# Attention and expert kernel: first iteration's score maxima in two halves of the queries, the last down products in thirds, and the first batch's gating moved into the last attention iteration

## The chip, the cores and the metric

One core of a Trainium2 chip runs the whole kernel. The metric is device time in microseconds (us) of one launch. Matrix products run on TensorE (PE in the profile), exponentials and other functions on ScalarE (ACT), element-wise work and reductions on VectorE (DVE), masks and copies on GpSimd (POOL); SyncE (SP) issues transfers.

## The reference

All data are float32; x has shape (2, 1024, 128): two batches of 1024 tokens.

```python
xn = _layernorm(x)
x = x + _L0_attn_ref(xn, ...) + _L0_ffn_ref(xn, ...)

# _L0_attn_ref: 16 heads of 8, no mask
q, k = _l2norm(q), _l2norm(k)
attn = softmax(g_scale * q @ k.T); out = attn @ v

# _L0_ffn_ref: 16 query heads over 4 key heads, rotary, causal; then 4 experts, 2 per token
x = x + _attention(_rmsnorm(x, g1), wq, wk, wv, wo)
x = x + _moe(_rmsnorm(x, g2), gate, w1, w2, w3)
# _moe: probs = softmax(xf @ gate); the top 2 weights, normalised, weigh the experts
#       h = silu(xf @ w1[e]) * (xf @ w3[e]); out = out + comb[:, e:e + 1] * (h @ w2[e])
```

## The kernel before

**Setup** (0 to about 50 us). Four chunks of 512 tokens are normalised, transposed and projected. Queries and keys are split into two parts of the precision that TensorE's fast float32 form keeps (`write_first_halves`, L672, on ScalarE; `write_second_cos_halves`, L875, and `write_second_rope_halves`, L869, on VectorE). GpSimd rotates (`rotate`), then clears and presets the second set of operand buffers: `clear_rows(1)` (L508, L509), a cast of the shift rows (L588) and a memset (L590).

**Eight iterations** (`ITERS`: two batches by four groups of four heads), each of 52 steps. A step is one score product (`score_step`, L1335) into one of two pairs of PSUM banks and one exponential on ScalarE (L726). Steps 0 to 31 are the unmasked cosine attention, in two halves of the queries; steps 32 to 37 the causal attention of the first half of the queries (tiles 0 to 3), steps 38 to 51 that of the second half. Two steps (for narrow blocks one) make a unit, whose value product (`value_unit`, L1354) follows some two steps later. After the last unit of a half VectorE copies the sums (`copy_sums`, L1009), TensorE transposes them and VectorE divides (job "out", L1302, L907, L910).

The exponentials of causal scores need the row maxima beforehand. They come from 18 "max" jobs an iteration (`MAX_JOBS`: two pairs of heads by nine fills; fills 4, 5 and 6 cover the query tiles 0 to 3 and parts of others): products of 33 rows (L1265) that VectorE reduces (L887 with the mask, L891 without). `shift_of_maxima` (L987 to L995) makes negated shifts of them in two parts, job "neg_max" transposes these (L1298) and copies them to `neg_max_t` (L974), and SyncE lays them as rows into the causal query operand (L471). In iterations 1 to 7 the first ten max jobs run in the iteration before; iteration 0 must do all 18 itself, at the steps of `FIRST_MAX_STEPS`.

Jobs hang on steps (`jobs_of`): in the order of steps TensorE issues score, jobs and value products (`fill_banks`), and VectorE empties the banks in the same order (`empty_banks`). Jobs take three PSUM banks in turn, so a job's fill waits until the bank that was filled three fills earlier has been read. Every engine works strictly in the order in which its instructions were written, SyncE's queue too. Jobs "rope" and "cos" transpose the operands of the next iteration, which SyncE lays out with 14 and 20 transfers (`lay_out_rope`, `lay_out_cos`, L420).

```python
for it in range(ITERS):
    if it < ITERS - 1:
        lay_out_rope(it + 1)
    ...
    sp.wait_ge(aux_read, fills_through("neg_max", it, 0))
    for h in range(GROUP):
        ...   # one transfer of two rows, L471
    if it < ITERS - 1:
        lay_out_cos(it + 1)
```

In iteration 7 jobs "att" and "wo" transpose and project the causal attention of the first batch (chunks 0 and 1, L1295) and sum the squares for the second normalisation.

**Experts** (from about 523 us). The root of the mean squares is taken on ScalarE, inverted on VectorE (L933), the tokens are normalised (L939), transposed (L1418) and copied with g2 as the factor (L737). Four chunks of 512 tokens by 12 blocks: two up products (`up`, L1425, L1426), Silu (L775), the gated product on VectorE (L1201); after three blocks `down` (L1440, 24 records) and `add_expert` (L1189). In chunks 0 and 1 the gating of a batch lies between blocks 1 and 5: `gate` (L1432), transposes (L1448), an exponential with a table load before and after it, comparing and ranking (21 small steps on VectorE). The four chunks of the output are stored one after the other (L480).

## Time and profile before

| | us |
|---|---|
| median of three runs (667.37 to 670.61) | 668.68 |
| the profiled execution | 668.55 |
| its span | 666.8 |
| TensorE busy, share of the span | 624.2, 94% |
| ScalarE busy | 465.0, 70% |
| VectorE busy | 377.3, 57% |
| GpSimd busy | 105.4, 16% |
| chain that ended last: TensorE, VectorE | 77%, 16% |

Busy time is the sum over an engine's instructions. In a timeline, a line gives the start, the time from the first start to the last end, engine, line of the kernel, operation, output and inputs with their shapes, the count of instructions put together, and in brackets how long the engine was idle before and what released it.
### The profile page before, as it was taken

Reading aid. Unit: us, or ns where it says so; the run is one execution under the profiler, and the core shown is the slowest. Engines: PE = TensorE matmul, PEld = TensorE weight load, DVE = VectorE, ACT = ScalarE, POOL = GpSimd, SP = SyncE. Lnnn points to the kernel's source line nnn. Section 1 sums busy time; section 2 is a strip of 40 time slices with the busy share of each in tenths; the row PEclk is TensorE's granted clock in tenths of the full one; section 3 lists DMA queues with packets and bytes.
Section 4 is the critical chain, followed back from the end, with each engine's and each line's share of the span. In section 5 each row is a group of like instructions: output and inputs, shape, how many; then the busy total and the mean of one; then the engine's idle time right before and its main releaser. Section 6 shows DMA issues by size and latency. Waiting matters only on the chain.

```text
span 666.8 us, 11655 instructions
## 1 busy us (share of the span) xinstructions
PE 624.2 (94%) x4222; PEld 289.9 (43%) x4222; DVE 377.3 (57%) x1094; ACT 465.0 (70%) x531; POOL 105.4 (16%) x257
## 2 busy tenths in 40 slices
PE   7878889999999999999999999999999899999996
PEld 6555333333333343333333333343333456565664
DVE  6897875564655556556555554655552366533433
ACT  1567768888898888889889888988988634422221
POOL 4584002102100310210021021022001310000000
PEclk9889999999999999999999999999999999999999
DMA  3002213113031220407222040221000000000000
GB/s 89 1 6 43 36 19 61 26 24 57 11 49 22 45 39 11 65 5 186 34 34 49 3 64 13 37 43 25 1 3 1 1 0 1 17 0 17 1 16 16
DMA packets 17527, 19.52 MB, mean 29 GB/s; under 512 B 6720, under 2 KB 14144, under 8 KB 17472
## 3 DMA queue, kind: packets, MB, share of 16 engines
q1 hardware_dynamic: 15072, 18.50, 15.6%
q8 instruction: 34, 0.56, 0.4%
q10 hardware_dynamic: 2400, 0.30, 0.3%
q14 instruction: 21, 0.17, 0.1%
HBM read 3.84 MB, written 1.05 MB: 7 GB/s over the span
## 4 chain that ended last, share of the span: by engine, by line
PE 77%; DVE 16%; issue 3%; ACT 2%; DMA 1%; SPq 0%; POOL 0%; DVEq 0%; ACTq 0%; POOLq 0%
PE ps L1354 28%; PE ps L1335 19%; PE ps L1440 7%; PE ps L1265 6%; PE ps L1425 5%; PE ps L1426 5%; PE ps L1302 3%; DVE neg_piece L891 3%; DVE masked_scores L887 3%; DVE out_t L1009 2%; PE ps L1288 1%; ACT probs L726 1%; PE ps L1284 1%; DVE probs L1201 1%; DVE xn L825 1%
## 5 line engine op out<-in xcount | busy, mean ns | idle before, releaser
L726 ACT ACTIVATE probs<-ps 128x1024 f32<-128x1024 f32 (+2 forms) x416 | 393.7, 991 | 73.9 <-PE ps L1335 68.3
L887 DVE CUSTOM_DVE_ANT_0 masked_scores<-ps,mask_q 128x384 bf16<-128x384 f32 (+3 forms) x256 | 111.6, 487 | 67.9 <-PE ps L1265 67.5
L1354 PE MATMUL ps<-probs,v_cos_pad 128*32 128x512 f32 x1024 | 136.4, 605 | 0.0
L1335 PE MATMUL ps<-q_cos_t,k_cos_t 64*128 64x512 f32 x512 | 121.2, 472 | 1.4 <-ACT probs L726 1.4
L601 POOL TENSOR_SCALAR_AFFINE_SELECT probs<-probs 128x512 f32<-128x512 f32 x64 | 40.5, 638 | 404.9 <-ACT probs L726 404.9
L1335 PEld LDWEIGHTS ps<-q_cos_t,k_cos_t 64*128 64x128 f32 x512 | 47.7, 184 | 116.8 <-ACT probs L726 75.1
L891 DVE TENSOR_REDUCE neg_piece<-ps 128x1 f32<-128x512 f32 x128 | 82.1, 684 | 20.0 <-PE ps L1265 20.0
L775 ACT ACTIVATE probs<-ps 128x512 f32<-128x512 f32 x48 | 28.5, 596 | 79.3 <-PE ps L1426 71.7
L1265 PE MATMUL ps<-k_causal_t,q_causal_t 33*128 33x512 f32 (+3 forms) x384 | 63.9, 370 | 18.5 <-DVE neg_piece L891 10.6
L1354 PE MATMUL ps<-probs,v_causal_pad 128*32 128x512 f32 (+3 forms) x768 | 78.5, 496 | 0.3 <-POOL probs L601 0.3
L1335 PE MATMUL ps<-q_causal_t,k_causal_t 64*128 64x512 f32 (+3 forms) x384 | 72.4, 404 | 3.9 <-ACT probs L726 2.3
L1201 DVE TENSOR_TENSOR probs<-probs,ps 128x512 f32<-128x512 f32 x48 | 32.9, 686 | 63.5 <-ACT probs L775 59.0
L1335 PEld LDWEIGHTS ps<-q_causal_t,k_causal_t 64*128 64x128 f32 x384 | 34.5, 184 | 76.9 <-issue 43.5
L1425 PE MATMUL ps<-probs,parts_cos 128*128 128x512 f32 x96 | 49.5, 598 | 0.2
L1265 PEld LDWEIGHTS ps<-k_causal_t,q_causal_t 33*128 33x128 f32 x384 | 34.9, 186 | 32.7 <-DVE neg_piece L891 18.4
L1440 PEld LDWEIGHTS ps<-parts_rope,probs 128*128 128x128 f32 x384 | 44.5, 192 | 10.6 <-DVE probs L1201 10.6
L1426 PE MATMUL ps<-probs,parts_cos 128*128 128x512 f32 x96 | 49.0, 592 | 0.0
L1440 PE MATMUL ps<-parts_rope,probs 128*128 128x128 f32 x384 | 45.9, 276 | 2.1 <-DVE probs L1201 2.0
L1009 DVE COPY out_t<-ps 128x512 f32<-128x512 f32 x32 | 22.1, 690 | 34.1 <-PE ps L1354 34.1
L1354 PEld LDWEIGHTS ps<-probs,v_cos_pad 128*32 128x32 f32 x1024 | 20.1, 108 | 34.2 <-issue 25.6
L907 DVE RECIPROCAL recip<-ps 128x16 f32<-128x16 f32 x32 | 8.2, 258 | 43.2 <-PE ps L1302 43.2
L1426 PEld LDWEIGHTS ps<-probs,parts_cos 128*128 128x128 f32 x96 | 18.2, 190 | 23.0 <-issue 23.0
(153 smaller groups left out, 468.6 us busy)
## 6 DMA issues: line engine op xcount, KB each, us to landing
q_causal_t<-parts_t_rope SPq DMA_DIRECT2D x64, 64.0 KB
q_cos_t<-parts_t_cos SPq DMA_DIRECT2D x56, 64.0 KB
k_cos_t<-parts_t_cos SPq DMA_DIRECT2D x28, 64.0 KB
k_cos_t<-parts_t_cos SPq DMA_DIRECT2D x56, 32.0 KB
parts_cos<-in_w SPq DMA_DIRECT2D x2, 768.0 KB, 5.5
x_tok<-in_x SPq DMA_DIRECT2D x4, 256.0 KB, 4.1
k_causal_t<-parts_t_rope SPq DMA_DIRECT2D x16, 64.0 KB
k_causal_t<-parts_t_rope SPq DMA_DIRECT2D x32, 32.0 KB
```

Source lines behind the costliest of these rows:

```text
L601: pool.affine_select(out=triangle, in_=triangle, compare_op=ALU.is_ge, fill=0.0, base=0, pattern=[[0, GROUP], [1, P]], channel_multiplier= ...
L726: act.activation(step_probs(n), step_scores(n), ACT.Exp).then_inc(probs_ready, 1)
L887: ins = dve.tensor_tensor_reduce(out=masked_scores[:, head % 2, at:at + keys], in0=scores, in1=mask_q[:, BANK - keys:BANK], scale=-1.0, sc ...
L891: ins = dve.tensor_reduce(to, scores, AX.X, ALU.max, negate=True)
L1009: dve.tensor_copy(out_t[:, half * BANK:(half + 1) * BANK], acc).then_inc(sums_copied, 1)
L1201: dve.tensor_tensor(hidden[e % 2][:, h, :], gated[k % 2], ps[:, 2 + k % 2, :], ALU.mult)\
L1265: ins = pe.matmul(aux(m + i)[:, at - keys:at], rounded(q_causal_t[it % 2][rows, pair, t * P:(t + 1) * P]), rounded(k_causal_t[it % 2][rows ...
L1335: ins = pe.matmul(slot(n)[:, i, at:at + width], rounded(keys[:, j * P:(j + 1) * P]), rounded(queries[:, q0:q0 + width]), start=True, stop= ...
L1354: ins = pe.matmul(acc[32 * h:32 * h + 32, lo:], v, unit_probs(n)[:, h, lo:], start=j == 0, stop=True, skip_group_check=True)
L1425: pe.matmul(ps[:, k % 2, :], w_1[:, e, h * P:(h + 1) * P], tokens, start=True, stop=True)
L1426: pe.matmul(ps[:, 2 + k % 2, :], w_3[:, e, h * P:(h + 1) * P], tokens, start=True, stop=True)\
L1440: ins = pe.matmul(ps[:, 4 + e % 2, t * DIM:(t + 1) * DIM], hidden[e % 2][:, h, t * P:(t + 1) * P], w_2[:, e * HT + h, :], start=h == 0, st ...
```

## The change

- **Maxima of iteration 0 by halves.** `FIRST_MAX_JOBS` puts the six jobs of fills 4, 5, 6 first (steps 6 to 14) and the other twelve at steps 16 to 33; two "neg_max" jobs, at steps 17 and 35; shifts and their rows are made for one half of the queries at a time, with 8 transfers of one row of 512 each, before and after the layout of the next cosine operands. The score of step 32 waits for the first half's rows, that of step 38 (`HALF_1_STEP`) for the second half's. The first ten max jobs of iteration 1 move to `FIRST_EARLY_STEPS`.
- **Setup.** The memsets of the second buffers move to the beginning of GpSimd's program, the cast waits for all split halves; the warm-up products at steps 3 and 4 go.
- **Gating of the first batch in iteration 7.** Output projections at steps 6 and 23; then Newton's iteration on VectorE in place of the root on ScalarE, the normalisation, the transposes of the expert inputs (steps 28, 30), gate products (34), logits (39), exponential (43) and ranking (46). The second batch's root is by Newton as well; five table loads go.
- **Start of the experts.** The first two up products come around the last output's transposes. Expert inputs and logits lie in other buffers.
- **Last down products by thirds.** The last expert's down products run block by block of the hidden dimension into four banks, each tile is summed by itself, and the last chunk is stored in two transfers.

```diff
+FIRST_MAX_JOBS = (tuple(n for n, (pair, fill) in enumerate(MAX_JOBS) if fill in (4, 5, 6)),
+                  tuple(n for n, (pair, fill) in enumerate(MAX_JOBS) if fill not in (4, 5, 6)))
+FIRST_MAX_STEPS = ((6, 8, 9, 11, 12, 14), (16, 18, 19, 21, 22, 24, 25, 26, 28, 29, 31, 33))
+FIRST_EARLY_STEPS = (36, 38, 40, 42, 43, 45, 46, 48, 49, 51)
+HALF_1_STEP = COS_STEPS + 6
...
-        out += [(step, 0, ("max", 0, n)) for n, step in enumerate(FIRST_MAX_STEPS)]
-        out += [(24, 0, ("out", 0, 0)), (29, 0, ("neg_max", 0, 0)), (12, 0, ("rope", 1, 0)), (15, 0, ("rope", 1, 1))]
-        out += [(step, 0, ("cos", 1, n)) for n, step in enumerate((28, 30))]
+        for half in range(2):
+            out += [(step, 0, ("max", 0, n)) for n, step in zip(FIRST_MAX_JOBS[half], FIRST_MAX_STEPS[half])]
+        out += [(17, 0, ("neg_max", 0, 0)), (35, 0, ("neg_max", 0, 1)), (24, 0, ("out", 0, 0))]
+        out += [(13, 0, ("rope", 1, 0)), (15, 0, ("rope", 1, 1)), (27, 0, ("cos", 1, 0)), (30, 0, ("cos", 1, 1))]
...
-        out += [(3, 0, ("att", it, 0)), (4, 0, ("att", it, 1)), (28, 0, ("wo", it, 0)), (32, 0, ("wo", it, 1))]
+        out += [(3, 0, ("att", it, 0)), (4, 0, ("att", it, 1)), (6, 0, ("wo", it, 0)), (23, 0, ("wo", it, 1))]
+        out += [(28, 0, ("xf", it, 0)), (30, 0, ("xf", it, 1)), (34, 0, ("gate", it, 0)), (39, 0, ("logits", it, 0))]
...
+LOGIT_EXPS_STEP, GATING_STEP = ITERS * STEPS - 9, ITERS * STEPS - 6
...
+            def lay_out_first_shifts(half):
+                sp.wait_ge(aux_read, fills_through("neg_max", 0, half))
+                for h in range(GROUP):
+                    for s in range(HALVES):
+                        row = (h % 2) * HEAD_ROWS + SHIFT_ROW + s
+                        first = 2 * SEQ_TILES * h + SEQ_TILES * s + CT * half
+                        sp.dma_start(q_causal_t[0][row:row + 1, h // 2, half * BANK:(half + 1) * BANK],
+                                     neg_max_t[first:first + CT, :]).then_inc(neg_max_laid, 16)
...
+                if it == 0:
+                    lay_out_first_shifts(0)
+                    lay_out_cos(1)
+                    lay_out_first_shifts(1)
+                    continue
                 sp.wait_ge(aux_read, fills_through("neg_max", it, 0))
...
             clear_rows(0)
+            clear_rows(1)
+            pool.memset(k_cos_t[1][:, :, :], 1.0).then_inc(rows_cleared, 1)
...
-            clear_rows(1)
+            pool.wait_ge(cos_halves, CHUNKS)
+            pool.wait_ge(rope_halves, CHUNKS)
             pool.wait_ge(cos_shift_steps, 9)
             pool.tensor_copy(rounded(q_cos_t[1][:, :, :]), rest_of_q[:, :].unsqueeze(2).to_broadcast([P, 2, SEQ]))\
                 .then_inc(rows_cleared, 1)
-            pool.memset(k_cos_t[1][:, :, :], 1.0).then_inc(rows_cleared, 1)
...
             for n in range(ITERS * STEPS):
+                if n == LOGIT_EXPS_STEP:
+                    exponentials_of_logits(0)
...
             def invert_rms(b):
                 tiles = slice(b * SEQ_TILES, (b + 1) * SEQ_TILES)
-                dve.wait_ge(gating_done["rms"], b + 1)
-                dve.reciprocal(s_var[:, tiles], sum_sq[:, tiles]).then_inc(gating_done["rms_inverse"], 1)
-                dve.wait_ge(gating_done["rms_inverse"], b + 1)
+                dve.wait_ge(gating_done["mean_squares"], b + 1)
+                mean, inverse, rest = sum_sq[:, tiles], s_var[:, tiles], s_diff[:, tiles]
+                link_rms(dve.tensor_scalar(inverse.bitcast(mybir.dt.int32), mean.bitcast(mybir.dt.int32), -0.5, ROOT_BITS,
+                                           ALU.mult, ALU.add))
+                for _ in range(4):
+                    link_rms(dve.tensor_tensor(rest, inverse, inverse, ALU.mult))
+                    link_rms(dve.tensor_tensor(rest, rest, mean, ALU.mult))
+                    link_rms(dve.tensor_scalar(rest, rest, -0.5, 1.5, ALU.mult, ALU.add))
+                    link_rms(dve.tensor_tensor(inverse, inverse, rest, ALU.mult))
...
                     if a == 1:
                         mean_squares(0)
+                        invert_rms(0)
+                        normalise_f(0)
+                        normalise_f(1)
+                elif kind == "xf":
+                    dve.wait_ge(aux_filled, m + 1)
+                    dve.tensor_scalar(xf_t[:, a * CHUNK:(a + 1) * CHUNK], aux(m), g2_col[:, :], None, ALU.mult)\
+                       .then_inc(aux_read, 1)
...
+                if n == GATING_STEP:
+                    compare(0)
+                    rank(0, 0, 6)
+                    weigh(0)
...
+                elif kind == "xf":
+                    pe.wait_ge(gating_done["normalised"], a + 1)
...
                 if n % STEPS == COS_STEPS:
-                    pe.wait_ge(neg_max_laid, (it + 1) * LAID["neg_max"])
+                    pe.wait_ge(neg_max_laid, neg_max_through(shifts_of(it) if it else 1))
+                if n == HALF_1_STEP:
+                    pe.wait_ge(neg_max_laid, neg_max_through(2))
...
+                elif n == END:
+                    pe.wait_ge(probs_ready, ITERS * STEPS)
+                    pe.wait_ge(expert_weights_landed, 48)
+                    pe.wait_ge(aux_read, fills_through("xf", ITERS - 1, 1))
+                    up(0, 0)
...
+            def last_down():
+                c, e = CHUNKS - 1, EXPERTS - 1
+                pe.wait_ge(experts_done["outputs_summed"], c * EXPERTS + (e + 1))
+                for h in range(HT):
+                    pe.wait_ge(experts_done["hidden"], c * (EXPERTS * HT) + (e * HT + max(h, 1) + 3))
+                    for t in range(CT):
+                        ins = pe.matmul(ps[:, last_banks[t], t * DIM:(t + 1) * DIM],
+                                        hidden[e % 2][:, h, t * P:(t + 1) * P], w_2[:, e * HT + h, :],
+                                        start=h == 0, stop=h == HT - 1, skip_group_check=True)
+                        if h == HT - 1:
+                            ins.then_inc(experts_done["last_tiles"], 1)
```

## Rows read from the trace of the kernel before

**Rows 1.** windows of iterations 0, 1: us, busy PE, PEld, DVE, ACT, POOL (instructions), PEclk, DMA

```profile
47.00:104.00 57.00, 49.90 (x341) 22.75 (x344) 45.66 (x112) 41.69 (x47) 11.50 (x10) 0.98 0.22 36
104.00:161.00 57.00, 54.65 (x414) 20.89 (x415) 32.03 (x100) 48.96 (x52) 7.78 (x25) 1.00 0.22 35
...
62.00:99.90 37.90, 32.59 (x233) 12.40 (x229) 29.91 (x93) 26.04 (x27) 0.00 (x0) 1.00 0.15 24
```

**Rows 2.** chain of waits around the first causal score of iteration 0: start us, us, what

```profile
97.88 1.95 DMA q_causal_t<-neg_max_t
99.88 0.50 PE ps L1335 x2
```

**Rows 3.** timeline of SyncE's queue: start us, us, engine line, transfer, count

```profile
4.31 0.43 SPq L413 DMA_DIRECT2D g_col<-in_g_scale  x1
...
95.80 2.69 SPq L471 DMA_DIRECT2D q_causal_t<-neg_max_t  x4
98.60 1.94 SPq L420 DMA_DIRECT2D k_cos_t<-parts_t_cos  x3
...
110.26 1.17 SPq L420 DMA_DIRECT2D q_cos_t<-parts_t_cos  x2
```

**Rows 4.** timeline of the setup and iteration 0's first steps; in brackets idle before, releaser

```profile
18.97 1.55 POOL L549 TENSOR_TENSOR probs<-probs,cos_t 128x640 f32<-128x640 f32 x1 [9.82 <-DVE probs L836]
...
53.49 2.60 POOL L588 CAST q_cos_t<-rest_of_q 128x2048 fp32r<-128x2048 f32 x1
54.26 2.91 DVE L875 TENSOR_TENSOR parts_cos<-probs,parts_cos 128x1024 fp32r<-128x1024 f32 x1
...
57.21 1.03 ACT L726 ACTIVATE probs<-ps 128x1024 f32<-128x1024 f32 x1 [2.20 <-DVE parts_cos L875]
...
59.21 1.23 DVE L875 TENSOR_TENSOR parts_cos<-probs,parts_cos 128x1024 fp32r<-128x1024 f32 x1 [1.30 <-ACT parts_cos L672]
```

**Rows 5.** timeline of TensorE, scores of steps 30 and 38 of iteration 0

```profile
96.38 0.50 PE L1335 MATMUL ps<-q_cos_t,k_cos_t 64*128 64x512 f32 x2
...
105.88 0.50 PE L1335 MATMUL ps<-q_causal_t,k_causal_t 64*128 64x512 f32 x2
```

**Rows 6.** timeline of TensorE, the projections of chunks 2 and 3

```profile
28.70 4.76 PE L1236 MATMUL ps<-w_qk,probs 128*128 128x416 f32 x8 [2.10 <-DVE probs L836]
...
37.01 3.06 PE L1236 MATMUL ps<-w_qk,probs 128*128 128x416 f32 x8 [0.69 <-DVE probs L836]
```

**Rows 7.** window, TensorE only, within these projections: us, busy (records), granted clock, DMA share, GB/s

```profile
30.00:30.50 0.50, 0.50 (x2) 0.50 0.00 0
```

**Rows 8.** timeline of VectorE in iteration 7 and in the ranking of the experts

```profile
491.49 0.26 DVE L907 RECIPROCAL recip<-ps 128x16 f32<-128x16 f32 x1 [0.16 <-PE ps L1302]
...
501.70 0.69 DVE L965 TENSOR_TENSOR xn<-xn,ps 128x512 f32<-128x512 f32 x1 [2.58 <-PE ps L1295]
...
544.07 0.17 DVE L1135 TENSOR_TENSOR g_rank<-g_rank,g_cmp 128x8 f32<-128x8 f32 x1
544.28 0.17 DVE L1134 TENSOR_TENSOR g_rank<-g_rank,g_cmp 128x8 f32<-128x8 f32 x1
```

**Rows 9.** timeline of TensorE from iteration 7 to the first down products' end

```profile
495.37 0.50 PE L1335 MATMUL ps<-q_cos_t,k_cos_t 64*128 64x512 f32 x2
495.80 1.16 PE L1295 MATMUL ps<-w_o,parts_rope 128*128 128x128 f32 x8
...
500.08 0.50 PE L1335 MATMUL ps<-q_causal_t,k_causal_t 64*128 64x512 f32 x2
...
523.02 0.42 PE L1354 MATMUL ps<-probs,v_causal_pad 128*32 128x128 f32 x8 [0.30 <-POOL probs L601]
...
540.64 1.02 PE L1425 MATMUL ps<-probs,parts_cos 128*128 128x512 f32 x2
```

**Rows 10.** timeline of the last down products and the last sums

```profile
659.99 2.94 PE L1440 MATMUL ps<-parts_rope,probs 128*128 128x128 f32 x24 [1.41 <-DVE probs L1201]
...
662.98 1.13 DVE L1189 SCALAR_TENSOR_TENSOR x_tok<-ps,comb,x_tok 128x128 f32<-128x128 f32 x4 [2.00 <-PE ps L1440]
```

More of the change, by code:

```diff
@@ L33 @@
 BANK = 512
+ROOT_BITS = float(0x5F3759DF)
 HALVES = 2
@@ L474, in _ @@
                     lay_out_cos(it + 1)
-            for c in range(CHUNKS):
+            for c in range(CHUNKS - 1):
                 b, t0 = divmod(c * CT, SEQ_TILES)
@@ L481, in _ @@
                   .then_inc(experts_done["stored"], 16)
-            sp.wait_ge(experts_done["stored"], 16 * CHUNKS)
+            for t in range(TILES - CT, TILES, 2):
+                b, t0 = divmod(t, SEQ_TILES)
+                dst = out[b, t0 * P:(t0 + 2) * P, :].rearrange("(t p) d -> p t d", p=P)
+                sp.wait_ge(experts_done["last_tiles_summed"], t + 2 - (TILES - CT))
+                sp.dma_start(dst, x_tok[:, t * DIM:(t + 2) * DIM].rearrange("p (t d) -> p t d", t=2))\
+                  .then_inc(experts_done["stored"], 16)
+            sp.wait_ge(experts_done["stored"], 16 * (CHUNKS + 1))
         @block.gpsimd
@@ L778, in _ @@
                         copy_xf(3)
-                    if c < BATCH and k == 1:
-                        copy_logits(c)
+                    if c == 0 and k == 1:
+                        copy_attention(2)
+                        copy_attention(3)
+                    if c == 1 and k == 1:
+                        copy_logits(1)
         @block.vector
@@ L1110, in tiles_of, with subtract_greatest @@
                 return slice(b * SEQ_TILES, (b + 1) * SEQ_TILES)
[L1112 to L1114 removed]
+            def subtract_greatest(b, bank):
+                logits_ps = bank.rearrange("p (t c n) -> p c t n", t=CT, c=CHUNKS)[:, 2 * b:2 * b + 2, :, 0:EXPERTS]
                 g_max = g_cmp[:, 0, tiles_of(b)]
@@ L1180, in add_expert @@
             def add_expert(c, e):
-                dve.wait_ge(experts_done["down_products"], c * EXPERTS + (e + 3))
+                last = (c, e) == (CHUNKS - 1, EXPERTS - 1)
+                if not last:
+                    dve.wait_ge(experts_done["down_products"], c * EXPERTS + (e + 3))
                 if e == 0:
@@ L1188, in add_expert @@
                     at = (c * CT + t) * EXPERTS + e
+                    if last:
+                        dve.wait_ge(experts_done["last_tiles"], t + 1)
+                    bank = last_banks[t] if last else 4 + e % 2
                     ins = dve.scalar_tensor_tensor(
-                        out=acc_t, in0=ps[:, 4 + e % 2, t * DIM:(t + 1) * DIM], scalar=comb[:, at:at + 1], in1=acc_t,
+                        out=acc_t, in0=ps[:, bank, t * DIM:(t + 1) * DIM], scalar=comb[:, at:at + 1], in1=acc_t,
                         op0=ALU.mult, op1=ALU.add)
-                ins.then_inc(experts_done["outputs_summed"], 1)
+                    if last:
+                        ins.then_inc(experts_done["last_tiles_summed"], 1)
+                if not last:
+                    ins.then_inc(experts_done["outputs_summed"], 1)
+            dve.wait_ge(buffers_cleared, 9)
+            for n in range(END + 1):
+                if n == GATING_STEP:
+                    compare(0)
+                    rank(0, 0, 6)
+                    weigh(0)
+                for job in JOBS_AT.get((n, 0), []):
+                    empty_banks(job)
+                for unit in UNITS_AT.get(n, []):
+                    if unit % UNITS_AN_ITERATION in LAST_OF_HALF:
+                        copy_sums(unit)
+                for job in JOBS_AT.get((n, 1), []):
+                    empty_banks(job)
             for c in range(CHUNKS):
@@ L1281, in fill_banks @@
                     pe.wait_ge(rest_landed, 32)
+                elif kind == "xf":
+                    pe.wait_ge(gating_done["normalised"], a + 1)
+                elif kind == "gate":
+                    pe.wait_ge(aux_read, fills_through("xf", it, 1))
+                elif kind == "logits":
+                    pe.wait_ge(aux_read, fills_through("gate", it, 0))
                 if kind == "cos":
@@ L1296, in fill_banks @@
                                         start=True, stop=True)
+                elif kind == "xf":
+                    for t in range(CT):
+                        ins = pe.transpose(aux(m)[:, t * P:(t + 1) * P], f_stage[a][:, t * DIM:(t + 1) * DIM], ident[:, :])
+                elif kind == "gate":
+                    for c in range(2):
+                        ins = pe.matmul(aux(m)[32 * c:32 * c + 32, :], w_gate[:, :], xf_t[:, c * CHUNK:(c + 1) * CHUNK],
+                                        start=True, stop=True, skip_group_check=True)
+                elif kind == "logits":
+                    for t in range(CT):
+                        ins = pe.transpose(aux(m)[:, t * P:(t + 1) * P], logits_of_batch[0][:, t * P:(t + 1) * P], ident[:, :])
                 elif kind == "neg_max":
@@ L1390, in _, with up @@
             pe.wait_ge(buffers_cleared, 9)
+            def up(c, k):
+                e, h = divmod(k, HT)
+                tokens = xf_t[:, c * CHUNK:(c + 1) * CHUNK]
+                pe.wait_ge(experts_done["hidden"], c * (EXPERTS * HT) + k + 1)
+                pe.matmul(ps[:, k % 2, :], w_1[:, e, h * P:(h + 1) * P], tokens, start=True, stop=True)
+                pe.matmul(ps[:, 2 + k % 2, :], w_3[:, e, h * P:(h + 1) * P], tokens, start=True, stop=True)\
+                  .then_inc(experts_done["up_products"], 1)
             for n in range(END + 1):
@@ L1486, in _ @@
                     up(c + 1, 0)
-                down(c, EXPERTS - 1)
+                    down(c, EXPERTS - 1)
+            last_down()
 def kernel(**inputs):
```

178 lines of the change are left out of this document (76 added, 102 removed).

## The prediction

> **What bounds the kernel now.** I read the busy time by stretch first. In iteration 1, which stands for 1 to 7, TensorE works 54.65 of 57.0 us, ScalarE 48.96 and VectorE 32.03: TensorE sets the pace. In iteration 0 it works 49.90, and VectorE 45.66; between 62.0 and 99.9, where all 18 maxima of that iteration are squeezed in, TensorE is idle for 37.90 - 32.59 = 5.3 us [rows 1]. The chain of waits shows the last 0.75 us of it: the first causal score waits for the transfer that lays out the shift rows [rows 2]. Third, the queue of SyncE: what the change splits and reorders is issued there, one transfer after another: 4 of 8 KB in 2.69 us (0.67 each), and the 20 of the next cosine operands, back to back from 98.60 to 110.26 + 1.17 = 111.43, that is 12.83 us (0.58 to 0.65 each) [rows 3]. Last I read the start of iteration 0, the last iteration and the end.
>
> **Start of iteration 0: 1.5 us saved.** VectorE's second cosine halves took 2.91 us at 54.26, beside a 2.60 us cast of GpSimd, and 1.23 us at 59.21 without one; the exponential waited 2.20 us for the first of them [rows 4]. The change delays that cast until all halves are written and moves three memsets into the 9.82 us in which GpSimd waits before its first rotation [rows 4], so they cost nothing. Saved: 2.91 - 1.23 = 1.7; ScalarE then has its own writes in the way, I take 1.5. The two dropped warm-ups (steps 3, 4) stand beside ScalarE's chain: nothing.
>
> **Maxima of iteration 0: 3.4 us by step 30.** 18 jobs go from steps 6 to 27 to steps 6 to 33. Of the 5.3 us idle, 0.75 is the shift wait; of the other 4.5 I let 1.8 remain, because pairs on neighbouring steps (8 and 9, 18 and 19, 25 and 26, 28 and 29) still find VectorE at the head before: 2.7 saved. Two jobs that stood ahead of step 30 now follow it: 0.7. Step 30, at 96.38 [rows 5], comes at 96.38 - 1.5 - 2.7 - 0.7 = 91.5. Bounds: all waits gone, 89.7; none gone, 94.2.
>
> **The new wait: step 38.** The maxima of the second half of the queries now end at step 33, and their rows have to lie in place at step 38, not 32. But SyncE takes its work in the order written: the 8 transfers of half 0 (free, step 17 to 32), the whole cosine layout of iteration 1, and only then the 8 transfers of half 1. The layout waits for the cosine transposes at step 30. Before, the copy ended some 1.9 us after step 30 (98.26; the queue went on at 98.60, [rows 3]); so it starts at 91.5 + 1.9 = 93.4, ends 12.8 later at 106.2, and the 8 shift transfers at 0.67 take 5.4: 111.6. The landing takes 1.4: the last of four ended its issue at 95.80 + 2.69 = 98.49, and the score followed at 99.88 [rows 2, 3]. So step 38 begins at 113.0; before, at 105.88 [rows 5]. Behind the waiting score stand all of TensorE's work, and through it ScalarE and VectorE. TensorE would arrive at about 105.88 - 4.9 - 0.75 = 100.2 (the jobs between are as many as before), so it idles 12.8 us. Loss at step 38: 113.0 - 105.88 = 7.1, all savings so far inside it. Whatever is saved ahead of step 30 is worth its full amount, whatever lies between 30 and 38 nothing.
>
> The price of a 2 KB transfer is not in the trace. Bounds: 0.43, a single small load [rows 3], which gives 1.9 less; above, 0.67. I take 0.67, since the 8 KB rows of the same pair of tensors are the nearest, and 64 KB ones cost no more. If bytes counted, 2 KB would cost 0.17, the eight 1.3, and the sum below would be 4 us lower. The Trainium skill ("DMA: Bandwidth & Descriptors", Rules for kernel authors) says to merge small transfers because below 64 KB one pays mostly overhead; by that rule the 16 instead of 4 are dear, and the trace agrees.
>
> **Clock.** After 2.10 us without work at 26.6 to 28.7, the granted clock was 0.50 (1.2 GHz, the lower of the two levels), and the next eight projections took 4.76 us instead of 3.06 [rows 6, 7]. After 12.8 us it will be low as well: 1.7 by those rows, and part of it stands beside ScalarE; I take 1.5 (bounds 0 and 1.8). Three more maxima follow step 38: 0.3 each on TensorE, half hidden, 0.4. Iteration 0: 7.1 + 1.5 + 0.4 = **+9.0**.
>
> **Iteration 7.** Both output projections (1.1 each) come ahead of step 24 instead of at 28 and 32, so step 28 would be at 495.37 + 2.2 = 497.6 [rows 9]. VectorE has the last maximum and its shift behind it before 491.49, now 1.1 later: 492.4. Then the second projection's sum: three passes of 0.69 and a small one, 2.3; Newton's root, 1 + 4 x 4 = 17 dependent operations on 128x8 at the pitch of the ranking (544.07 to 544.28), 0.207 each, 3.5; two normalisations, 1.3: 499.5 [rows 8]. Only behind that do two read-outs of step 24 (about 0.55 each, 0.26 of it the reciprocal of [rows 8]) and the copy of the negated maxima (0.3) follow: 500.1, 500.6, 500.9. The transposes at step 28 use the bank that the first of these read-outs frees, so TensorE waits from 498.0 to 500.1: 2.1 us, with the value products behind it. The shift rows: 500.9 + 2.7 + 1.4 = 505.0; step 32 would be reached at 504.7, and starts at 505.0 instead of 500.08: +4.9. The second projection is no longer there: +3.8. The gate products (1.05) and the logits' transposes hide behind ScalarE, which ends the waits of steps 36 to 41, for all but 0.5: **+4.3**. Bounds: +1 (no waits) and +6.5 (the clock falls in the 2.1 us too, as it did after 2.10, and the roots run at 0.25).
>
> **Start of the experts.** From the end of the last value products (523.02 + 0.42 = 523.44) to the end of the first down products (540.64) it took 17.2 us [rows 9]. Now TensorE needs only four up products of 1.72, the last output's transposes 0.6, two attention transposes 1.04, two projections 1.85 and the down products 2.7: 13.1, and nothing waits, as the expert inputs are long copied: -4.1. Later in that chunk 0.7 of waits for VectorE (the weights' 21 small steps) go: -0.7. Five table loads fewer on ScalarE lie beside TensorE's work. The second batch's root, 3.5 us on VectorE, fits between two hidden products, as ScalarE's two loads did. **-4.8** (bounds -3.5 and -5.5).
>
> **The end.** The last down products started at 659.99, 1.4 us after the last up products, took 2.94, and then came 1.13 us of sums [rows 10]. Two thirds now run while the last product is gated; the last third (8 of 24 records, 0.95) ends at about 661.4, the sums, four in a row behind those of expert 2, at 662.05 instead of 664.11: 2.06; half as many bytes in the last store: 0.15, an estimate. **-2.2** (bounds -1.5, -2.9).
>
> **Sum.** 9.0 + 4.3 - 4.8 - 2.2 = +6.3. The profiled execution took 668.55 (span 666.8, 1.75 around it), 0.13 under the median of the three runs; 668.55 + 6.3 = 674.8.
>
> **The rivals.** (1) *The queue holds nobody up*: faster. The place is SyncE between steps 30 and 38: 6.8 us remain from the copy at 93.4 to step 38 at 100.2; less 1.4 for landing, 5.4 us for 28 issues. Below 0.19 us each there is no wait, step 38 comes 5.7 us earlier than before instead of 7.1 later, the clock stays up, and the sum is -5.7 + 0.4 + 4.3 - 4.8 - 2.2 = -8.0: 660.5. Against it: 0.58 to 0.67 in every row of that queue, up to eight in a row; for it: 0.43 of a lone load. [...] Chance 0.08.
> (2) *Cheaper than I price it, no change*: transfers at 0.43 (-1.9), no loss by the clock (-1.5), iteration 7 with half its waits (-1.5): 669.9. For it: a bank or a read-out may come earlier than my steps. 0.18.
> (3) *Iteration 7 as expensive as its bound*, the clock falling there too: 674.8 + 2.2 = 677, and with step 30 at 94.2, 679.7. 0.08.
> (4) *The gating isn't ready in time* and the experts start late: each us late counts in full. Its steps (34, 39, 43, 46 of 52) lie so far ahead of the end that I give it no chance of its own.
>
> **Numbers.** The forecast has 0.66, its own range 672 to 679. A difference under 0.5% (3.3 us) can't be told from none here. Faster 0.08 (rival 1), same 0.18 (rival 2), slower 0.66 + 0.08 = 0.74. The range reaches from rival 2 to rival 3: 669.0 to 680.0; outside stand rival 1 and tails of 2 and 3, 0.15.
>
> **What would show it.** In the profile after: the chain of waits goes through SyncE's queue, from the cosine layout through 8 shift issues, to the score at step 38, with some 12 us of idle TensorE around 100 to 113 and a granted clock of 0.5 behind it; the halves at 54.3 in 1.2 to 1.5 us; no wait at step 32 of iteration 0; in iteration 7 a wait of about 2 us for VectorE's read-out at the expert inputs' transposes; no gap between value products and up products; the last sums ending 2 us sooner after the last up products. I am wrong if step 38 starts before 108, or if the 28 issues take less than 15 us together.

## The result and the profile after

The changed kernel takes 680.15 us (median of four runs, 678.25 to 681.22) against 668.58 for the kernel before, run beside it: 1.0163 times as long, interval 1.0127 to 1.0199. It is slower, as forecast, and by more: 11 us instead of 6.3. The profiled execution took 679.41 (before 668.55), its span is 677.7 (before 666.8). The forecast was 674.8 with a range of its own of 672 to 679, the stated range 669.0 to 680.0: the profiled time lies near the upper end, the median just above it. One of the twelve runs of e9 below ran at a granted clock of 0.55 throughout and took 972.96 us; it is left out of what is said of e9. What follows is read from the two traces.

The page's busy times of the kernel after, to be held against the table of before:

```profile
PE 624.7 (92%) x4199; PEld 288.3 (43%) x4199; DVE 384.8 (57%) x1133; ACT 455.8 (67%) x516; POOL 104.6 (15%) x257
```

TensorE works as long as before (624.2) while the span grew by 10.9: by these sums the loss is time in which TensorE waited. Its list of waits (line, what it waited for, us in total, times, the longest) has one at its head that took 0.8 in the kernel before, and another, new one of 1.9 further down:

```profile
PE ps L1432 <- DMA q_causal_t<-neg_max_t: 12.1, 1, 12.1
...
PE ps L1385 <- DVE att_causal L954: 1.9, 1, 1.9
```

How far each point of the kernel lies behind the same point of the kernel before, in the two profiled executions:

| start or end of | before | after | behind | step of the prediction: forecast | measured |
|---|---|---|---|---|---|
| step 6 | 62.19 | 64.20 | +2.01 | start of iteration 0: -1.5 | +2.0 |
| step 30 | 96.38 | 95.28 | -1.10 | steps 6 to 30: -3.4 | -3.1 |
| step 38 | 105.88 | 116.63 | +10.75 | steps 30 to 38: +12.0 | +11.9 |
| iteration 1 | 121.27 | 134.56 | +13.29 | steps 38 to 51: +1.9 | +2.5 |
| iteration 7 | 464.53 | 477.61 | +13.08 | iterations 1 to 6: 0 | -0.2 |
| last value products, end | 523.44 | 541.65 | +18.21 | iteration 7: +4.3 | +5.1 |
| up products of chunk 1, start | 565.94 | 579.21 | +13.27 | start of the experts: -4.8 | -4.9 |
| span | 666.8 | 677.7 | +10.9 | the end: -2.2 | -2.4 |

All steps but the first lie within 0.8 us of their forecast. The first is off by 3.5, and has the wrong sign.

**The wait at step 38.** SyncE's queue in the kernel after (start, us from first start to last end, transfers), first line and last two, against the cosine layout of [rows 3]:

```profile
97.18 1.94 SPq L451 DMA_DIRECT2D k_cos_t<-parts_t_cos  x3
...
108.85 1.17 SPq L451 DMA_DIRECT2D q_cos_t<-parts_t_cos  x2
110.06 5.39 SPq L496 DMA_DIRECT2D q_causal_t<-neg_max_t  x8
```

and TensorE's timeline there:

```profile
103.85 0.66 PE L1398 MATMUL ps<-ident,out_t 128*128 128x128 f32 x4
116.63 0.79 PE L1432 MATMUL ps<-q_causal_t,k_causal_t 64*128 64x512 f32 x2 [12.13 <-DMA q_causal_t<-neg_max_t]
...
117.78 1.50 PE L1451 MATMUL ps<-probs,v_causal_pad 128*32 128x384 f32 x8
```

The layout holds the queue from 97.18 to 110.02, 12.84 us; only then do the eight transfers of 2 KB follow, 5.39 for all eight; the score starts 1.18 after that, when the last has landed. It is the chain that the prediction wrote down. Behind the wait the granted clock is 0.50, the level of 1.2 GHz, and the score takes 0.79 instead of 0.50. From windows on the kernel after (us, busy time of each engine with its instructions, granted clock, DMA share, GB/s):

```profile
116.70:117.20 0.50, 0.50 (x2) 0.43 (x4) 0.00 (x0) 0.00 (x0) 0.00 (x0) 0.50 0.00 0
121.00:123.00 2.00, 1.62 (x21) 0.61 (x10) 1.77 (x4) 2.00 (x4) 0.00 (x0) 1.00 0.00 0
```

**Iteration 7.** Timeline of the kernel after, VectorE:

```profile
507.81 0.17 DVE L987 TENSOR_SCALAR s_var<-s_mean 128x8 int32<-128x8 int32 x1
...
511.27 1.29 DVE L996 TENSOR_TENSOR parts_cos<-xn,s_var 128x512 f32<-128x512 f32 x2
512.48 0.25 DVE L951 RECIPROCAL recip<-ps 128x16 f32<-128x16 f32 x1
512.76 0.29 DVE L954 TENSOR_TENSOR att_causal<-ps,recip 128x128 f32<-128x128 f32 x1
```

and TensorE:

```profile
510.67 0.50 PE L1432 MATMUL ps<-q_cos_t,k_cos_t 64*128 64x512 f32 x2
513.11 1.11 PE L1385 MATMUL ps<-ident,parts_cos 128*128 128x128 f32 x4 [1.94 <-DVE att_causal L954]
...
514.88 1.72 PE L1451 MATMUL ps<-probs,v_cos_pad 128*32 128x512 f32 x8
```

Newton's 17 operations take 511.27 - 507.81 = 3.46, the read-outs of the "out" job follow the normalisation, and the transposes at step 28 wait 1.94 for the first of them. The clock falls there too: the four transposes take 1.11 (0.66 at full clock), the value product 1.72 (1.06).

**Start.** VectorE's first statistics and GpSimd's memsets in the kernel after:

```profile
6.47 0.17 DVE L853 SCALAR_TENSOR_TENSOR s_var<-s_diff,s_var 128x8 f32<-128x8 f32 x1
6.68 1.75 DVE L854 TENSOR_SCALAR s_mean<-s_mean 128x8 f32<-128x8 f32 x1
...
8.72 0.17 DVE L858 TENSOR_TENSOR roots<-roots,s_var 128x8 f32<-128x8 f32 x1
8.92 0.43 DVE L859 TENSOR_SCALAR roots<-roots 128x8 f32<-128x8 f32 x1
...
16.72 0.17 DVE L854 TENSOR_SCALAR s_mean<-s_mean 128x8 f32<-128x8 f32 x1
```

```profile
6.59 1.81 POOL L560 MEMSET q_causal_t<- 128x2048 f32 x1
8.34 0.99 POOL L561 MEMSET k_causal_t<- 128x1024 f32 x1
9.27 1.83 POOL L565 MEMSET k_cos_t<- 128x2048 f32 x1
```

A TENSOR_SCALAR on 128x8 that takes 0.17 in the second batch (16.72) takes 1.75 here and ends at 8.43, 0.03 after the memset that began just before it; the next one, at 8.92, ends at 9.35, again 0.02 after a memset (9.33). TENSOR_TENSOR between them keeps its 0.17. The scales come 2.01 later (10.97 against 8.96; 0.2 of it because the second half of the tokens was ready 0.2 later in this execution), the warm-ups run out before the first tokens are there, and the first projections run at the low clock, 4.27 instead of 2.96:

```profile
12.43 0.66 PE L1306 MATMUL ps<-ident,xn 128*128 128x128 f32 x4 [2.18 <-DVE xn L869]
...
15.28 4.27 PE L1316 MATMUL ps<-w_qk,probs 128*128 128x416 f32 x8
```

At the first second halves the delay is 2.83 (57.09 against 54.26). They take 1.22 instead of the 2.91 of [rows 4], so 1.69 comes back, as forecast. Then the value product ahead of step 6 runs at the low clock after an idle 1.97, 1.94 instead of 1.07. 2.83 - 1.69 + 0.87 = 2.01, the whole of the first row of the table.

### The profile page after: what moved, and what is told of

It reads as the page before. It is cut to its first block, busy times and chain, and to the rows that moved or that the text cites. A ratio compares the mean times of both kernels' runs of the same rounds, so it can differ in the third digit from the quotient of the medians.

```text
span 677.7 us, 11649 instructions
## 1 busy us (share of the span) xinstructions
PE 624.7 (92%) x4199; PEld 288.3 (43%) x4199; DVE 384.8 (57%) x1133; ACT 455.8 (67%) x516; POOL 104.6 (15%) x257
## 4 chain that ended last, share of the span: by engine, by line
PE 77%; DVE 15%; SPq 2%; issue 2%; ACT 2%; DMA 1%; POOL 0%; DVEq 0%; ACTq 0%; POOLq 0%
PE ps L1451 27%; PE ps L1432 19%; PE ps L1345 6%; PE ps L1542 6%; PE ps L1493 5%; PE ps L1494 5%; PE ps L1398 2%; DVE neg_piece L935 2%; DVE masked_scores L931 2%; SPq L451 2%; DVE out_t L1085 2%; PE ps L1374 1%; PE ps L1370 1%; ACT probs L788 1%; DVE xn L869 1%
## 5 line engine op out<-in xcount | busy, mean ns | idle before, releaser
L1451 PE MATMUL ps<-probs,v_cos_pad 128*32 128x512 f32 x1024 | 137.9, 611 | 0.0
L1493 PE MATMUL ps<-parts_cos 128*128 128x512 f32 x96 | 49.6, 598 | 0.2
L1494 PE MATMUL ps<-parts_cos 128*128 128x512 f32 x96 | 49.0, 592 | 0.0
L1542 PEld LDWEIGHTS ps<-parts_rope,probs 128*128 128x128 f32 x360 | 41.9, 192 | 8.2 <-DVE probs L1281 7.6
L1542 PE MATMUL ps<-parts_rope,probs 128*128 128x128 f32 x360 | 42.8, 275 | 0.4 <-DVE probs L1281 0.3
L1494 PEld LDWEIGHTS ps<-parts_cos 128*128 128x128 f32 x96 | 18.2, 190 | 23.0 <-issue 23.0
```

What stands on the lines that cost most here:

```text
L1451: ins = pe.matmul(acc[32 * h:32 * h + 32, lo:], v, unit_probs(n)[:, h, lo:], start=j == 0, stop=True, skip_group_check=True)
L1493: pe.matmul(ps[:, k % 2, :], w_1[:, e, h * P:(h + 1) * P], tokens, start=True, stop=True)
L1494: pe.matmul(ps[:, 2 + k % 2, :], w_3[:, e, h * P:(h + 1) * P], tokens, start=True, stop=True)\
L1542: ins = pe.matmul(ps[:, 4 + e % 2, t * DIM:(t + 1) * DIM], hidden[e % 2][:, h, t * P:(t + 1) * P], w_2[:, e * HT + h, :], start=h == 0, st ...
```

## The experiments

The expectations say "theory" for the chain above. Each experiment changes the kernel after, if nothing else is said.

**e1: the second half's shift rows ahead of the cosine layout.**

```diff
                     lay_out_first_shifts(0)
-                    lay_out_cos(1)
                     lay_out_first_shifts(1)
+                    lay_out_cos(1)
```

> The changed kernel, but SyncE issues the 8 transfers of the second half's shift rows before the layout of the next cosine operands, not behind it. If the order in that queue is what holds step 38 (theory): the copy of the negated maxima ends at about 102.2, 8 issues of 0.67 end at 107.6, landing 1.2, step 38 at 108.8 instead of 116.6, TensorE idle some 4.3 us instead of 12.1; the layout then ends at about 120.5 and lands before iteration 1 needs it, so 7.8 us are won: 671.6 beside 679.4 for the profiled run of the changed kernel. Rival: the layout is wanted just as urgently, and the wait only moves to the first score of iteration 1: step 38 early, but the total won is 3 us or less, 676 or more.

Measured: 672.12 (ten runs), ratio to before 1.0048 (1.0024 to 1.0073), profiled 671.25: 8.2 less than the kernel after by the profiled executions, 8.0 by the medians. TensorE's timeline:

```profile
103.74 0.66 PE L1398 MATMUL ps<-ident,out_t 128*128 128x128 f32 x4
108.16 0.79 PE L1432 MATMUL ps<-q_causal_t,k_causal_t 64*128 64x512 f32 x2 [3.77 <-DMA q_causal_t<-neg_max_t]
```

Step 38 comes at 108.16 instead of 116.63, and the layout, now from 107.17 to 120.35, makes nothing wait. The order of the queue alone is worth 8.2 us of the 11. A wait of 3.77 is left, for eight issues behind maxima that end at step 33 and a transposition at step 35. And the kernel is still slower than the one before: the order alone does not decide the sign.

**e2: the three memsets back behind the rotations.**

```diff
             clear_rows(0)
-            clear_rows(1)
-            pool.memset(k_cos_t[1][:, :, :], 1.0).then_inc(rows_cleared, 1)
...
+            clear_rows(1)
+            pool.memset(k_cos_t[1][:, :, :], 1.0).then_inc(rows_cleared, 1)
             pool.wait_ge(cos_halves, CHUNKS)
```

> The changed kernel with GpSimd's three memsets of the second buffers behind the last rotation again, as before; the cast still waits for the halves. Theory: the early memsets hold up VectorE's small TENSOR_SCALAR steps of the first statistics (1.75 us for one that takes 0.17), and with them the whole setup. Then that step takes 0.25 or less, the first projections run at a granted clock of 1.0 (2.96 us instead of 4.27), step 6 comes at about 61.5 instead of 64.2, everything behind it 2.7 us earlier: 676.7. Rival 1: the delay comes from the tokens landing later or is chance, the step stays slow or step 6 stays at 64: 679.4. Rival 2: late memsets slow the second cosine halves instead (2.9 us each instead of 1.22): 678 to 681.

Measured: 677.54 (four runs), ratio 1.0132 (1.0085 to 1.018), 2.6 less than the kernel after by the medians, but the two intervals overlap, so the time alone shows nothing; what follows is from the trace. Step 6 comes at 62.66, 1.5 earlier, where 61.5 was expected. VectorE and GpSimd:

```profile
6.76 0.38 DVE L854 TENSOR_SCALAR s_mean<-s_mean 128x8 f32<-128x8 f32 x1
6.85 0.31 DVE L856 TENSOR_SCALAR roots<-s_var 128x8 f32<-128x8 f32 x1
```

```profile
6.59 0.52 POOL L564 MEMSET choose<- 128x512 f32 x1
```

The 1.75 are gone. What is left of the delay is the same thing on a small scale: the statistics reach this point 0.17 us after the next, short memset has begun, and wait for its end. The first halves took 1.22 beside the memset that now runs there, so it is the cast that they must be kept from. The clock fell in the setup as well (first projections 4.06), and the halves start at 55.39, still 1.13 behind the kernel before: the missing microsecond at step 6. It did not fall in iteration 7 behind a wait of 1.95; that iteration takes 62.86 instead of 64.04, so the fall costs 1.2 there.

**e3: the two dropped warm-ups back.**

```diff
                     pe.wait_ge(other_rows_copied, 4)
+                if 2 <= n <= 4:
                     warm_up(WARM_UP, 5)
```

> The changed kernel with the warm-up products at steps 3 and 4 again. Theory: without them the granted clock falls in the 1.97 us of idle time ahead of step 5, and the products from 62.3 to 66 run at half speed; with them the value product at 62.33 takes 1.07 instead of 1.94, step 6 comes about 1.0 earlier and the rest with it: 678.4. Rival (my prediction's term of nothing): they stand beside ScalarE's chain, step 6 stays at 64.2 and the time at 679.4.

Measured: 679.79 (four runs), ratio 1.0159 (1.0119 to 1.0199): no difference. The clock stayed up (the value product took 1.06), but the next score stands behind the warm-up, 1.60 long, and the exponential waits for it; measured from the halves (which begin at 58.67 in this execution, 1.6 later), step 6 comes 0.2 earlier. What the warm-ups give, they take.

**e4: the old iteration 0 under the rest of the change.** The maxima's steps, the single "neg_max" job, the four shift transfers, the warm-ups and the memsets behind the rotations are those of before, with one difference: the cast now stands behind the last memset and no longer ahead of it. Iteration 7, the experts and the end are those of the change.

```diff
+FIRST_MAX_STEPS = (6, 7, 8, 10, 11, 13, 14, 16, 17, 18, 19, 20, 21, 22, 23, 25, 26, 27)
...
-                if it == 0:
-                    lay_out_first_shifts(0)
-                    lay_out_cos(1)
-                    lay_out_first_shifts(1)
-                    continue
```

> The changed kernel with setup and iteration 0 as before (maxima, shift rows, memsets, cast, warm-ups); the gating in iteration 7, the start of the experts and the end as changed. If the parts add up as the trace of the changed kernel reads (iteration 0 +13.1 with the small rest of iterations 1 to 6, iteration 7 +5.1, start of the experts -4.9, end -2.4): 668.55 - 2.2 = 666.4, ratio to before 0.997. Rival: iteration 7 is dearer or cheaper when it doesn't follow a late iteration 0, or the end's gain hangs on something else: outside 665 to 668.

Measured: 666.72 (twelve runs), ratio 0.9972 (0.9947 to 0.9997), profiled 665.3. By the medians the parts add up (666.4 expected). In the trace they do so only with the cast's new place: it now begins behind the first of the second cosine halves,

```profile
54.06 1.81 POOL L621 MEMSET k_cos_t<- 128x2048 f32 x1
55.82 1.92 POOL L623 CAST q_cos_t<-rest_of_q 128x2048 fp32r<-128x2048 f32 x1
```

```profile
54.04 1.22 DVE L898 TENSOR_TENSOR parts_cos<-probs,parts_cos 128x1024 fp32r<-128x1024 f32 x1
```

which takes 1.22 instead of 2.91, and step 6 comes at 61.00, 1.2 before the kernel before. Iteration 1 starts at 119.98, 1.3 before the kernel before and 14.58 before the kernel after, while iteration 7 takes the same (64.16, after 64.04). The changes to setup and iteration 0 turn a kernel that would be slightly faster into one that is slower.

**e5: the kernel before with nothing but the three memsets moved.**

```diff
             clear_rows(0)
+            clear_rows(1)
+            pool.memset(k_cos_t[1][:, :, :], 1.0).then_inc(rows_cleared, 1)
...
-            clear_rows(1)
             pool.wait_ge(cos_shift_steps, 9)
...
-            pool.memset(k_cos_t[1][:, :, :], 1.0).then_inc(rows_cleared, 1)
```

> The kernel before with one thing moved: GpSimd's three memsets of the second buffers to the beginning, as in the changed kernel; the cast stays behind the last rotation and doesn't wait. Theory: two effects that nearly cancel. VectorE's first two TENSOR_SCALAR steps of the statistics wait for the memset (1.6 to 1.8 us instead of 0.2), so the first scales come 1.5 to 2.0 later than 8.96; the cast then ends ahead of the second cosine halves, which take 1.2 instead of 2.9 us. Step 6 within 1 us of 62.2, the time within 667.5 to 670. Rival (the term of my prediction): the memsets cost nothing and the 1.5 us of the halves are won: 667, step 6 at 60.7.

Measured: 671.8 (nine runs), ratio 1.0049 (1.0028 to 1.007), profiled 671.22: +3.0 by the medians (668.84 beside it; 1.9 to 4.7 by the interval), +2.67 by the profiled executions, more than either side expected. VectorE:

```profile
6.58 1.84 DVE L810 TENSOR_SCALAR s_mean<-s_mean 128x8 f32<-128x8 f32 x1
```

and TensorE:

```profile
14.91 4.65 PE L1236 MATMUL ps<-w_qk,probs 128*128 128x416 f32 x8
```

The scales come at 10.97, as in the kernel after; the projections take 4.65 at the low clock. Step 6 is 2.67 later, although the halves (1.22 at 57.99) gave 1.7 back. This is the cost of the memsets alone, without the rest of the change: the step that I had set at nothing.

**e6: e4, and in iteration 7 the read-outs ahead of Newton's iteration.** The mean squares, the root and the normalisation follow the copy of the negated maxima; the expert inputs' transposes move to steps 32 and 33.

```diff
-        out += [(28, 0, ("xf", it, 0)), (30, 0, ("xf", it, 1)), (34, 0, ("gate", it, 0)), (39, 0, ("logits", it, 0))]
+        out += [(32, 0, ("xf", it, 0)), (33, 0, ("xf", it, 1)), (36, 0, ("gate", it, 0)), (40, 0, ("logits", it, 0))]
...
                     sum_squares(a)
-                    if a == 1:
...
                     dve.tensor_copy(neg_max_t[:, :], aux(m)[0:2 * GROUP * SEQ_TILES, 0:P]).then_inc(aux_read, 1)
+                    if it == ITERS - 1:
+                        mean_squares(0)
+                        invert_rms(0)
+                        normalise_f(0)
+                        normalise_f(1)
```

> The kernel of e4 with iteration 7 reordered: VectorE takes mean squares, Newton's root and the two normalisations only behind the copy of the negated maxima, and the transposes of the expert inputs go from steps 28 and 30 to 32 and 33, gate to 36, logits to 40. Theory: the root in front of the read-outs is what TensorE waits for at step 28 (1.95 us) and what makes the clock fall behind it (about 1.4 us); both go: 3.3 us less than e4, 663.4 as a median and 662.0 for a run like e4's profiled one. Rival: the gating is simply more work for TensorE and for the banks, and another wait (for a bank, or for the normalised inputs at step 32) takes the place of this one: less than 1.5 us won, 665.2 or more.

Measured: 664.81 (four runs), ratio 0.9926 (0.9904 to 0.9947), profiled 662.95, 2.35 less than e4. Step 28 in e4, and the same step in e6, on TensorE:

```profile
496.39 0.50 PE L1406 MATMUL ps<-q_cos_t,k_cos_t 64*128 64x512 f32 x2
498.84 0.66 PE L1360 MATMUL ps<-ident,parts_cos 128*128 128x128 f32 x4 [1.95 <-DVE att_causal L933]
...
499.97 1.94 PE L1425 MATMUL ps<-probs,v_cos_pad 128*32 128x512 f32 x8
```

```profile
495.43 1.06 PE L1425 MATMUL ps<-probs,v_cos_pad 128*32 128x512 f32 x8
496.42 0.98 PE L1406 MATMUL ps<-q_cos_t,k_cos_t 64*128 64x512 f32 x4
...
500.88 0.65 PE L1360 MATMUL ps<-ident,parts_cos 128*128 128x128 f32 x4
```

The wait is gone, and so is the fall of the clock behind it. Iteration 7 takes 61.78, 2.38 less than in e4 (3.3 expected); it remains 2.87 above before, of which 2.6 is TensorE's own added work (busy 58.22 instead of 55.60 in that iteration).

**e7: e6, and the cast waits for the halves.**

```diff
             pool.memset(k_cos_t[1][:, :, :], 1.0).then_inc(rows_cleared, 1)
+            pool.wait_ge(cos_halves, CHUNKS)
+            pool.wait_ge(rope_halves, CHUNKS)
             pool.wait_ge(cos_shift_steps, 9)
```

> The kernel of e6 with GpSimd's cast waiting for the second halves, as in the changed kernel (the memsets stay late). Theory: only the cast slows the halves, not the memsets; the halves take 1.2 us, step 6 comes 1.7 earlier than in e6 and the rest with it: 661.7. Rival: the memsets that now lie where the cast lay slow the halves as well, or ScalarE's chain has another end: 663 or more.

Measured: 663.59 (four runs), ratio 0.9908 (0.9888 to 0.9929), where 661.7 was expected. The expectation started from a wrong premise: in e6, as in e4, the cast already stood behind the last memset, so only one half gains, 1.23 instead of 1.53, and step 6 comes at 61.00 as in e6 (60.99). The profiled execution (665.72, the slowest of the four) shows something else. A window of it, and the same window in e9, which is the same kernel (columns as above):

```profile
80.00:85.00 5.00, 4.53 (x20) 1.40 (x24) 3.15 (x17) 1.87 (x2) 0.00 (x0) 0.50 0.53 87
```

```profile
80.00:85.00 5.00, 4.07 (x30) 1.40 (x30) 4.43 (x21) 2.71 (x3) 0.00 (x0) 1.00 0.54 88
```

TensorE's timeline there, in e7 and in e9:

```profile
80.47 0.79 PE L1322 MATMUL ps<-k_causal_t,q_causal_t 33*128 33x256 f32 x4 [0.74 <-DVE neg_piece L912]
81.19 1.93 PE L1427 MATMUL ps<-probs,v_cos_pad 128*32 128x512 f32 x8
```

```profile
80.50 0.50 PE L1322 MATMUL ps<-k_causal_t,q_causal_t 33*128 33x256 f32 x4 [0.74 <-DVE neg_piece L912]
80.94 1.07 PE L1427 MATMUL ps<-probs,v_cos_pad 128*32 128x512 f32 x8
```

The granted clock, behind the busy times, is 0.50 in e7 and 1.00 in e9. Both executions have the same two waits for VectorE's maxima ahead of it, 1.01 and 0.74; the value product behind them takes 1.93 in e7 and 1.07 in e9, and iteration 1 begins at 122.86 instead of 120.08. In one execution of a kernel a short wait costs its own length, in another 2.8 us more.

**e8: the change with the three faults mended.** Memsets late and warm-ups back; iteration 7 as in e6; both halves' shift rows ahead of the layout and in four transfers of two rows each instead of eight; the last maxima and the second transposition two steps earlier.

```diff
-FIRST_MAX_STEPS = ((6, 8, 9, 11, 12, 14), (16, 18, 19, 21, 22, 24, 25, 26, 28, 29, 31, 33))
+FIRST_MAX_STEPS = ((6, 8, 9, 11, 12, 14), (16, 17, 18, 20, 21, 22, 23, 25, 26, 28, 29, 31))
...
-                    for s in range(HALVES):
...
+                    first = (half * GROUP + h) * HALVES * CT
+                    sp.dma_start(q_causal_t[0][row:row + 2, h // 2, half * BANK:(half + 1) * BANK],
+                                 neg_max_t[first:first + HALVES * CT, :]).then_inc(neg_max_laid, 16)
```

> The changed kernel (maxima by halves) with everything mended: memsets late, warm-ups at steps 3 and 4, iteration 7 as in e6, the shift rows of each half in 4 transfers of two rows (the rows of a half stand together), the second half's ahead of the cosine layout, the last maxima at step 31 and the second transposition at 33 instead of 35. Theory: without the wait step 38 comes at about 102.5 (before: 105.88), so iteration 0 wins 3.0, iteration 7 costs 1.8, start of the experts and end give 4.9 and 2.4: 668.7 - 8.5 = 660.2. Rival: TensorE still waits at step 38 for rows, 2 us or more, and the clock falls behind it, as in e1: 663 or more, so that splitting the maxima is worth nothing even with the queue in order.

Measured: 662.26 (four runs), ratio 0.9897 (0.9875 to 0.9919), profiled 661.72, where 660.2 was expected. Step 38 has no wait:

```profile
102.06 0.66 PE L1402 MATMUL ps<-ident,out_t 128*128 128x128 f32 x4
102.65 0.50 PE L1437 MATMUL ps<-q_causal_t,k_causal_t 64*128 64x512 f32 x2
```

Step 38 comes at 102.65 (102.5 expected), but iteration 1 begins at 119.11, 2.2 and not 3.0 before that of the kernel before, and iteration 7 costs 2.9 instead of 1.8. The whole is 18 us faster than the change as it was made. It beats both kernels.

**e9 and e10: the old maxima (the kernel of e7) against the mended split (that of e8), in more runs.**

> The kernel of e7 (iteration 0's maxima as before, everything else mended) beside e10 (maxima by halves, queue in order), more runs on one chip. Is splitting the maxima worth anything once the queue is in order? By the landmarks iteration 1 starts at 119.1 in e8 and 120.1 in e6, which shares e7's iteration 0 but for 0.3 us of one cosine half: 1.0 us for the halves (theory). Rival: the split is worth nothing, the medians agree within 0.4 us.

> The kernel of e8 beside e9. Theory: 1.0 us below e9, from the wait for the shift rows at step 32 (0.75) and the maxima that no longer stand in a row; 662.3 beside 663.3. Rival: as e9 within 0.4 us.

Measured: 662.95 (e9), ratio 0.9919 (0.9894 to 0.9943), and 663.51 (e10, six runs), ratio 0.9916 (0.9891 to 0.994). In the profiled executions iteration 1 begins at 120.08 and 119.16, and the spans are 661.2 and 660.1; the fastest runs, 662.86 and 661.75, differ by the same 1.1. The medians differ by 0.56 the other way, and the ratios' intervals cover each other. That the split is worth a microsecond is what single executions show; the runs as a whole do not confirm it.

## Why the prediction was right in kind and short in size

- **Place and mechanism: right.** "SyncE takes its work in the order written" was the step on which the sign hung in the prediction. Start of the layout 1.9 behind step 30, its 12.84 us, 5.39 for eight small transfers, idle TensorE for 12.13 (12.8 forecast): each is in the trace, and e1 takes 8.2 us away by the order alone, though it leaves the kernel 3.4 us slower than before. The price, 0.67 for a transfer of 2 KB, was taken from those of 8 KB; the sum came out (5.4), the single price a little by luck: the issues take 0.57 to 0.64 with 0.04 between them, and a pause of 0.42 ahead of the last makes up the rest. The first half's eight took 4.99.
- **The size: partly luck.** 679.41 lies where rival 3 stood (677 to 679.7), with a late step 30 and the clock falling in iteration 7. The clock did fall there, but step 30, at 95.28 and beyond its bound of 94.2, was not late because the maxima's waits stayed; it was late by the start, which had been given no bound. Of the signs that the prediction named, the one that failed points there too: the halves came at 57.09, not 54.3.
- **The step that failed:** the memsets move "into the 9.82 us in which GpSimd waits before its first rotation [rows 4], so they cost nothing". They fill GpSimd's idle time, but they were costed against GpSimd alone, and what they hold up is VectorE, at the head of the whole chain. 2.0 us at the scales became 2.83 at the halves, and it ate the 1.7 that the cast's delay saved. e5 shows 3.0 for this edit by itself. Step 6 came at +2.0 instead of -1.5, and these 3.5 us, carried unchanged to step 30, to the layout and to step 38, are most of the 4.6 that the forecast fell short by. Some 0.3 of them belong to the cast: with the memsets late, in e4 and e8, step 6 comes at 61.00 and 61.02, 1.2 and not 1.5 before the kernel before. Here a rule would have helped, and it speaks against this part of the change. The Trainium skill ("SBUF — State Buffer", Who interferes with whom) says that VectorE and GpSimd share a pair of ports as an exclusive lock: a TENSOR_SCALAR in its two-port form waits for any GpSimd instruction that came first, an operation with two inputs in SBUF only for one that reads. The traces agree on all three: 1.75 beside a memset, 1.22 for the halves beside a memset (e2), 2.91 beside the cast [rows 4]. I had reckoned with the third case and not with the first.
- **Maxima: right** up to step 30 (-3.1, forecast -3.4). What of it is left at the end of the iteration, once the queue is in order, is 1 us in the traces of e9 and e10, and not confirmed by their runs.
- **Steps 38 to 51: 0.6 short,** and it is the maxima. "Three more maxima follow step 38: 0.3 each on TensorE, half hidden, 0.4". Without the stall (e8) these steps take 16.46 against 15.39 before: 1.07. The clock, then, 17.93 - 16.46 = 1.5, as forecast.
- **Iteration 7: right in its parts** (wait 1.94 for 2.1, Newton 3.46 for 3.5), 0.8 short in sum, within the bound that the fall of the clock had been given: it fell, and costs 1.2 (e2). That the shift rows decide step 32 was wrong: nothing waits there, and the step comes 5.8 later instead of 4.9 by the low clock ahead of it.
- **Experts and end: right** (-4.9 and -2.4 for -4.8 and -2.2). Value products and up products follow each other without a gap, and the last sums (2.28 for eight) end at 675.41, 1.97 sooner by the offset of 13.27:

```profile
671.69 2.87 PE L1555 MATMUL ps<-parts_rope,probs 128*128 128x128 f32 x24
```

```profile
673.13 2.28 DVE L1252 SCALAR_TENSOR_TENSOR x_tok<-ps,comb,x_tok 128x128 f32<-128x128 f32 x8
```

- **The warm-ups "nothing": right** within 0.2 (e3).

What stays open is whether the split of the maxima, mended, is worth its microsecond, and why the clock falls behind one wait and not behind its twin in another execution.

## What to carry to other kernels

A result that is ready early is of no use if the transfer that hands it on is written behind another's in the same queue: when a job is split, write down for each queue what now stands ahead of each half, and put the half that is waited for first. An engine's idle time is not by itself free for a moved instruction: GpSimd was idle, and its memsets held up VectorE's TENSOR_SCALAR (1.75 us instead of 0.17) while a TENSOR_TENSOR beside them kept its 0.17. Look for a row in which the same two operations already overlap. A wait of 2 us on TensorE should be costed with a fall of the clock, 0.9 to 1.7 us more in these traces, as a bound and not as a certainty.

## What the runs showed of the hardware that was not expected

- A VectorE operation on 128x8 can take 1.75 us instead of 0.17, beside a memset of GpSimd, and ends with it; how long it takes is the rest of the memset, so a tenth or two of a microsecond decide how long it is held: 0.22 in the kernel before, where it started at 6.45 and a memset ended at 6.65; 0.38 in e2, where it started at 6.76.
- The granted clock falls behind waits of the same length in one execution and not in another: in iteration 7 behind 1.94 in the kernel after and 1.95 in e4 (value products of 1.72 and 1.94), not behind 1.95 in e2 (1.06); in e7 behind waits of 1.01 and 0.74, not behind the same in e9. In the kernel after, a wait of 2.10 ahead of the third chunk's projections left them at 3.06, where the same wait in the kernel before made them 4.76 [rows 6]. A single profile can therefore carry up to 2.8 us that belong to no edit.
- A transfer of 2 KB holds SyncE's queue about as long as one of 8 KB or 64 KB: 0.57 to 0.64 each in the kernel after, beside 0.61 to 0.70 for 8 KB in the kernel before and 0.54 to 0.66 for the 32 and 64 KB of the cosine layout behind step 30.
